# Order of loads, VectorE work and one K unit at the beginning of a cross-attention kernel

### What is the reference?

```python
residual = hidden_states                       # x, 8 x 256 x 256
x = layer_norm(hidden_states, ln1_w, ln1_b)
q = (x @ q_w + q_b)                            # split into 16 heads
k = (encoder_hidden_states @ k_w + k_b)        # ctx, 8 x 1601 x 256
v = (encoder_hidden_states @ v_w + v_b)
scores = jnp.einsum('bhqd,bhkd->bhqk', q, k) * scale
scores = jnp.where(mask, scores, mask_value)
attn = jax.nn.softmax(scores, axis=-1)
out = jnp.einsum('bhqk,bhkd->bhqd', attn, v)
out = out.transpose(0, 2, 1, 3).reshape(B, LQ, D) @ cproj_w + cproj_b
hidden = out + residual
y = layer_norm(hidden, ln2_w, ln2_b)
y = jax.nn.gelu(y @ fc_w + fc_b, approximate=True)
y = y @ proj_w + proj_b
return hidden + y
```

### What does the change do?

On SyncE's queue, the rest of x is loaded right behind the scalar of the mask, the mask is stored later, Q is stored before the fourth K unit, and slot 0 is filled in the order Q, rest of K, mask. On ScalarE's queue the four loads of the next batch's context stand between the zeroing activations. On VectorE the moments and the inverse root of x stand together behind the second K evacuation, the mask rows behind Q, and the first two maxima, and the later two, follow each other without V tiles between. TensorE follows this order, and the first K unit of batch 1 is made before the third maxima instead of in group 0 of the loop.

```diff
--- before.py
+++ after.py
@@ -475,8 +475,7 @@
 
             sp.wait_ge(mask_steps, 3)
             sp.dma_start(some_scr.rearrange("o b -> b o"), some_b[:, 1:2]).then_inc(some_out, 16)
-            sp.wait_ge(mask_steps, 4)
-            sp.dma_start(mask_scr, mk_f).then_inc(mask_out, 16)
+            sp.dma_start(hid[:, 2 * QT:TOK, :], x[2 * QT:TOK].rearrange("n p d -> p n d")).then_inc(xrest_in, 16)
             sp.wait_ge(some_out, 16)
             sp.dma_start(some[:], some_scr[0].partition_broadcast(P)).then_inc(some_in, 16)
             store_k(0, 0, 0)
@@ -485,15 +484,17 @@
             sp.wait_ge(kst_zeroed, SLOTS * NJ)
             k_landed(sp, SOONER)
             fill_sooner(sp)
+            store_q(0)
             store_k(0, 0, 3)
-            store_q(0)
-            sp.wait_ge(mask_out, 16)
-            fill_mask(sp, first, 0, 0)
-            k_landed(sp, CH)
-            fill_k(sp, first, 0, 0, SOON)
+            sp.wait_ge(mask_steps, 4)
+            sp.dma_start(mask_scr, mk_f).then_inc(mask_out, 16)
             sp.wait_ge(pads_set, 3)
             sp.wait_ge(q_out, 32)
             fill_q(sp, first, 0, 0)
+            k_landed(sp, CH)
+            fill_k(sp, first, 0, 0, SOON)
+            sp.wait_ge(mask_out, 16)
+            fill_mask(sp, first, 0, 0)
             for c in range(CH):
                 store_k(0, 1, c)
             first_rows(0, 0)
@@ -713,17 +714,19 @@
             high(2)
             zero(2)
             high(3)
-            for i in range(3, SLOTS * NJ):
-                zero(i)
+            next_ctx(1, 0)
+            zero(3)
+            next_ctx(1, 1)
+            zero(4)
+            next_ctx(1, 2)
+            zero(5)
+            next_ctx(1, 3)
+            zero(6)
+            zero(7)
             act.wait_ge(kst_zeroed, SLOTS * NJ)
             constant_rows(act)
             first_fill(act, 0, 1)
-            next_ctx(1, 0)
-            next_ctx(1, 1)
             first_fill(act, 0, 2)
-            next_ctx(1, 2)
-            next_ctx(1, 3)
-            act.dma_start(hid[:, 2 * QT:TOK, :], x[2 * QT:TOK].rearrange("n p d -> p n d")).then_inc(xrest_in, 16)
             for b in range(B):
                 for n in range(STEPS):
                     if n == 10:
@@ -1020,38 +1023,39 @@
             dve.wait_ge(x_in, 16)
             for n in range(2 * QT):
                 x_stats(n)
-            x_moments(0, 2 * QT, 2 * QT)
-            mask_rows()
             dve.wait_ge(cols_in, 16)
             dve.wait_ge(rows_in, 16)
             k_evac(0, 0, 0)
             head(0)
             head(1)
             k_evac(0, 0, 1)
-            head(2)
+            dve.wait_ge(lo_done, CH)
+            x_moments(0, 2 * QT, 2 * QT)
             dve.wait_ge(ln_steps, XA_VAR)
-            dve.wait_ge(lo_done, CH)
             inverse_root(rs_rows(rs1, 0, 2 * QT), ln_steps, XA_VAR)
             x_normalise(0)
+            head(2)
+            xt_evac(0, 0)
             k_evac(0, 0, 2)
-            xt_evac(0, 0)
             head(3)
+            q_evac(0, 1)
             k_evac(0, 0, 3)
-            q_evac(0, 1)
+            mask_rows()
             nc.vector.memset(mx[:].bitcast(F32), 0.0).then_inc(mx_zeroed, 1)
             head(4)
             for c in range(CH):
+                head(5 + c)
                 k_evac(0, 1, c)
-                head(5 + c)
             nc.vector.memset(good[:], 1.0).then_inc(good_steps, 1)
             nc.vector.memset(SUMS, 0.0).then_inc(o_zeroed, 1)
             nc.vector.memset(att[:], 0.0).then_inc(att_zeroed, 1)
+            head(9)
+            head(10)
             max_evac(0, 0, 0, 0, 0)
-            head(9)
             max_evac(0, 0, 1, 1, 1)
-            head(10)
             head(11)
             head(12)
+            k_evac(1, 0, 0)
             max_evac(0, 1, 0, 2, 0)
             max_evac(0, 1, 1, 3, 1)
 
@@ -1063,7 +1067,7 @@
                     divide(b if s > 0 else b - 1, (s - 1) % SLOTS)
                 if max_of(b, g):
                     max_evac(*max_of(b, g), max_use(b, g), DEEP - 1)
-                if g in K_AT and more:
+                if g in K_AT and more and (b > 0 or g > 0):
                     k_evac(b + 1, *K_AT[g])
                 if g == CPROJ_AT and b > 0:
                     hidden(b - 1, u_use(b, g))
@@ -1360,26 +1364,27 @@
             v_unit(0)
             v_unit(1)
             k_unit(0, 0, 1)
+            k_unit(0, 0, 2)
             v_unit(2)
-            k_unit(0, 0, 2)
             v_unit(3)
+            k_unit(0, 0, 3)
             xt_unit(0, 0)
-            k_unit(0, 0, 3)
             v_unit(4)
             pe.wait_ge(wqc_in, 16)
             q_unit(0, 1)
             for c in range(CH):
+                v_unit(5 + c)
                 k_unit(0, 1, c)
-                v_unit(5 + c)
+            v_unit(9)
+            v_unit(10)
             pe.wait_ge(ones_in, 16 * 6)
             pe.wait_ge(sooner_in, 16 * (PARTS - 1))
             pe.wait_ge(xb_taken, 9)
             max_unit(0, 0, 0, 0)
-            v_unit(9)
             max_unit(0, 0, 1, 1)
-            v_unit(10)
             v_unit(11)
             v_unit(12)
+            k_unit(1, 0, 0)
             pe.wait_ge(peak_taken, 1)
             max_unit(0, 1, 0, 0)
             pe.wait_ge(peak_taken, 2)
```

### What did one profiled run look like?

The page is one execution under the profiler, slowest core; times in us unless marked ns, Lnnn a source line. Parts: engine busy times, 40 slices in busy tenths (PEclk is TensorE's granted clock), DMA queues, the critical chain, the costliest instruction groups (busy, mean ns, idle before and its releaser), DMA issues.

```text
span 696.1 us, 16715 instructions
## 1 busy us (share of the span) xinstructions
PE 659.8 (95%) x7026; PEld 469.7 (67%) x7026; DVE 369.4 (53%) x786; ACT 441.0 (63%) x469; POOL 124.8 (18%) x102
## 2 busy tenths in 40 slices
PE   3858999999999999999999999999999999998997
PEld 3745676666766666667666766766666555797897
DVE  6745655755455445554554455445744331766763
ACT  7204767776777677777767776777677899512320
POOL 7115031203120312031203120312000441011000
PEclk9877999999999999999999999999999999999999
DMA  6689675348544844484548354836453800000001
GB/s 215 165 275 303 235 257 186 130 185 276 166 144 181 272 164 168 170 272 147 182 172 271 132 209 167 269 113 234 138 182 111 310 3 1 1 31 16 16 32 33
DMA packets 51353, 113.76 MB, mean 163 GB/s; under 512 B 6922, under 2 KB 40066, under 8 KB 49994
## 3 DMA queue, kind: packets, MB, share of 16 engines
q1 hardware_dynamic: 39108, 79.50, 33.9%
q10 hardware_dynamic: 12166, 33.15, 13.4%
HBM read 65.30 MB, written 47.06 MB: 161 GB/s over the span
## 4 chain that ended last, share of the span: by engine, by line
PE 84%; ACT 5%; DVE 3%; DMA 3%; SPq 1%; ACTq 1%; issue 1%; DVEq 0%
PE O L1244 27%; PE U L1159 21%; PE S L1237 17%; PE S L1159 5%; ACT pr L655 5%; PE U L1352 3%; PE O L1352 3%; DMA k_scr<-kpart 2%; PE S L1225 2%; PE U L1288 2%; PE U L1214 2%; DVE g_lo L995 1%; DMA cols_s<-in_cols 1%; PE U L1205 1%; SPq L388 1%
## 5 line engine op out<-in xcount | busy, mean ns | idle before, releaser
L655 ACT ACTIVATE pr<-S 128x1024 f32<-128x1024 f32 x416 | 396.2, 1028 | 174.5 <-PE S L1237 138.3
L1244 PE MATMUL O<-pr,vsl 128*17 128x256 f32 x3328 | 211.4, 383 | 0.0
L1237 PEld LDWEIGHTS S<-qst,kst 64*128 64x128 f32 x1664 | 110.1, 186 | 77.0 <-issue 43.4
L1237 PE MATMUL S<-qst,kst 64*128 64x256 f32 x1664 | 147.2, 301 | 5.4 <-ACT pr L655 2.7
L1244 PEld LDWEIGHTS O<-pr,vsl 128*17 128x17 f32 x3328 | 81.6, 97 | 83.9 <-issue 17.2
L867 DVE TENSOR_REDUCE mx<-S 128x4 fp32r<-128x1024 f32 x64 | 77.7, 1216 | 37.8 <-PE S L1225 37.6
L572 POOL CAST c_hi<-cT 128x768 fp32r<-128x768 f32 (+1 forms) x28 | 23.9, 855 | 329.8 <-DMA cT<-in_ctx_t 197.1
L810 DVE TENSOR_SCALAR kpart<-U,cols_s 128x384 fp32r<-128x384 f32 (+1 forms) x60 | 37.6, 626 | 76.7 <-PE U L1159 76.4
L819 DVE TENSOR_TENSOR vsl<-U,rows_s 128x256 f32<-128x256 f32 (+1 forms) x91 | 34.6, 418 | 79.2 <-PE U L1159 79.1
L577 POOL TENSOR_TENSOR c_lo<-cT,c_hi 128x768 fp32r<-128x768 f32 (+1 forms) x32 | 61.7, 1932 | 6.3 <-ACT c_hi L650 4.0
L1159 PE MATMUL U<-c_hi,w_hi 128*128 128x384 f32 (+1 forms) x120 | 48.7, 406 | 12.2 <-POOL c_lo L577 11.7
(11 more groups left out here) (126 smaller groups left out, 807.9 us busy)
## 6 DMA issues: line engine op xcount, KB each, us to landing
kst<-k_scr SPq DMA_DIRECT2D x87, 400.2 KB
k_scr<-kpart SPq DMA_DIRECT2D x48, 384.0 KB, 3.1
v_scr<-vsl ACTq DMA_DIRECT2D x8, 1768.0 KB, 7.1
cT<-in_ctx_t ACTq DMA_DIRECT2D x21, 384.0 KB, 4.5
k_scr<-kpart SPq DMA_DIRECT2D x16, 449.0 KB, 2.9
qst<-q_scr SPq DMA_DIRECT2D x90, 64.0 KB
q_scr<-qpart SPq DMA_DIRECT2D x16, 256.0 KB, 2.6
cT<-in_ctx_t ACTq DMA_DIRECT2D x7, 449.0 KB, 4.2
```

The source lines that it names most:

```text
L655: nc.scalar.activation(pr[:, DEEP * ((GROUPS * b + g) % 2) + i, :], S[:, 2 * i:2 * i + 2, :] .rearrange("p a n -> p (a n)"), ACT.Exp).then ...
L1237: last = nc.tensor.matmul(S[:, 2 * i + g_, j * LQ:(j + 1) * LQ], kst[rows_, s, j, kt * P:(kt + 1) * P], qst[rows_, s, j, :], start=True, s ...
L1244: last = nc.tensor.matmul(O[32 * h:32 * h + VW, 0:LQ], vsl[:, par, s, kt, h * VW:(h + 1) * VW], pr[:, buf, h * LQ:(h + 1) * LQ], start=kt ...
```

### What were the times without the change?

| what | value |
|---|---|
| time, median of 3 runs | 698.83 us (698.27 to 698.98) |
| the profiled execution's own time | 697.91 us |
| its span | 696.1 us |
| mean granted TensorE clock | 0.979 |
| PE busy | 659.8 us (95%) |
| ACT busy | 441.0 us (63%) |
| DVE busy | 369.4 us (53%) |
| POOL busy | 124.8 us (18%) |

### What was predicted before the run?

The prediction took the first 58 us, before the exponentials, as the bound, a later start being paid in full. Its terms summed as 1.8 + 1.8 + 1 + 1 - 0.8 = 4.8 us, giving 694.0 us, range 690.0 to 698.0.

### What happened to the run time?

Run time stayed within half a per cent, down by 0.33%.

| what | before | changed |
|---|---|---|
| time, median of 7 runs each | 698.75 us | 696.06 us (695.11 to 697.28) |
| ratio to before | | 0.9967, 95% interval 0.9957 to 0.9977 |
| the profiled execution's own time | 697.91 us | 695.34 us |
| its span | 696.1 us | 693.6 us |
| mean granted TensorE clock | 0.979 | 0.989 |

The kernel is faster by 0.33%, 2.3 us by the ratio; 4.8 us were forecast. In a later comparison, beside a kernel before of 698.44 us, the changed kernel took 695.52 us. The two clocks in the table are those of the profiled executions alone: the other six of the changed kernel had 0.984 to 0.986, and the kernel before had 0.981 to 0.985 in the later comparisons.

A forecast was written before the change was run, and what follows sets the result against it.

The forecast's parts named there:

- The issues: On ScalarE's queue ahead of the first exponential: issuing two context loads (1.27 us) and the rest of x (0.51 us) is removed, 1.8 us.
- Room in the full stretch: DMA at 341 GB/s during the K stores: two earlier context loads leave, stores and next slot's fill land earlier, 1.5 to 2 us.
- the new fill order: Slot 0's fills: the mask arrives last and the fourth K store goes after Q, a loss of 0 to 1 us.
- Maxima in a row: Ahead of the first scores: maxima without V units between bring their rows earlier by about 1 us, so scores set no new limit.
- The K unit out of the loop: TensorE's loop: a K unit cited at 2.22 us leaves it but stands before the last maxima, counted as 1 us gained.

### Why was the prediction wrong: the direction held, the sum was about double?

The main cause of the gain is that ScalarE's queue no longer issues three loads between its last fill and the first exponential; the main cause of the shortfall is the K unit that was moved out of the loop, counted as a gain of 1 us and in fact a loss of 1.2 us. With only those three issues put behind the exponentials, the first exponential started at 56.61 instead of 58.38 us, and the kernel took 694.62 us beside 698.15 us. The whole change moved it to 56.10 us, 2.28 us earlier, and the span shrank by 2.5 us; the measured gain is 2.3 us.

**The issues, 1.8 us counted: right for the first exponential.** 1.27 + 0.51 us stood in the trace of the kernel before, and the first exponential came 1.77 us earlier when only these issues were moved. That kernel as a whole took 3.5 us less by the medians; its trace, of the slowest of its four runs, shows 2.3 us of that. The Trainium skill, page "DMA: Bandwidth & Descriptors", section "Issuing engines are not separate DMA queues", says that spreading DMAs over engines saves only the sequencer's time to start them, usually small beside the transfer. The traces agree on the size (0.5 to 0.7 us an issue, while the K stores were in flight for over 10 us), but here the engine's own work stood behind those issues.

**Room in the full stretch, 1.5 to 2 us counted for two context loads that leave it, and 0 to 1 us set off for the new fill order: mis-sized, 0.4 us was left of the two.** With the loads alone moved, ScalarE's queue, which waits for the K stores before it fills slot 2, was let go at 49.60 instead of 52.05 us: 2.45 us, where the estimate by bytes was 2.3 us. With the loads and the new order, but the K unit back in the loop, it was let go at 50.4 us, so the order took back 0.8 us; it puts the mask fill last in slot 0. In the changed kernel it was let go at 51.65 us (51.38 us when it was run again), so another 1.0 to 1.25 us came with the moved unit. By what way stays open: the unit runs only from 49.85 us, the first maxima were already 0.7 us later before it, and the four K stores started only 0.24 to 0.29 us later.

**Maxima in a row, 1 us counted: nothing of it reached the end in the changed kernel.** The last maxima were reduced 0.56 us earlier, and the exponentials still waited for ScalarE's queue. The new order, of which the maxima are a part, is not useless: with the loads alone, without that order, the row of maxima landed at 55.8 us and held the first exponential until 56.72 us, although the queue was through at 54.1 us. With loads and order, but the K unit back, the row landed at 53.96 us and the first exponential started at 54.98 us. In one comparison that kernel took 694.00 us and the loads alone 695.50 us, so the order was worth 1.5 us once the loads were moved, while by itself it cost 1.2 us (699.38 beside 698.15 us). No run separates the maxima from the rest of the order.

**The K unit out of the loop, 1 us counted as gain: this step failed, with the wrong sign.** The 2.22 us that the prediction cited for it belong to the second unit, which stays. The moved one ran before at 56.15 to 58.44 us, inside TensorE's wait for the first exponential. With the unit back in the loop and all else as changed, the kernel took 694.33 us beside 695.52 us on the same chip. The traces of these two tell where it went, to the sixth exponential, behind which all traces are alike:

- The first exponential started 0.86 us later in the changed kernel (55.84 for 54.98 us). This goes with the later release of ScalarE's queue that is left open above.
- From there to the maxima of the next slot TensorE needed 3.14 instead of 3.88 us: without the unit it saved only 0.74 us, for it waited instead.
- From these maxima to the sixth exponential the same work took 5.68 instead of 3.87 us, 1.81 us more. The granted clock was 0.50 (1.2 GHz) from 58 to 62 us in the changed kernel, and back at 1.00 (2.4 GHz) from 60 us with the unit back.

Together 0.86 - 0.74 + 1.81 = 1.93 us (64.66 for 62.73 us); the spans differ by 1.6 us and the medians by 1.2 us. With the unit back TensorE had been idle from 50.2 to 54.05 us, and the low stretch began between 52 and 54 us; in the changed kernel it was idle from 51.9 to 54.88 us, still at 1.00, and the low stretch began between 56 and 58 us. That moving the unit shifts the low stretch onto the later work is what both pairs of traces show; why the clock fell at just those times they do not. The Trainium skill, page "TensorE: Matmul & The Clock Gate", part 1, says that the gate sets the clock by how busy TensorE has been recently, at one of two levels, 1.2 or 2.4 GHz; the traces agree, with 0.50 from 54 to 58 us behind that idle time and 1.00 from 60 us behind the work that followed it.

Replaced by what was measured up to the first exponential, the sum is 1.8 us (issues) + 0.4 (net of room and order) + 0 (maxima) + 0.2 (from the first to the sixth exponential and behind it) = 2.4 us, and the span shrank by 2.5 us. Kernel by kernel, by the ratios, the loads alone give 3.1 us where 3.6 were counted; the order on top of them brings it to 4.0 us (ratio 0.9943, 0.9932 to 0.9955), where 0.2 was counted for it; and the moved unit, counted as 1 us more, takes it back to 2.3 to 2.6 us.

### What carries over to other kernels?

A transfer that nobody waits for can still hold an engine's own first work when it is issued from that engine's queue; look for "issue" as what ended an engine's idle time, and move those issues behind or beneath its instructions. That edit alone gave more than the whole change here (694.62 us beside 698.15 us). Before counting a unit as freed, look at when it ran: a row of the same line a few us later is another unit, and one that ran in a wait can cost time when it is moved out of it (1.2 us here). When freed DMA room is counted, follow the queue's order to the transfer that ends the wait, because a new order on that queue can give the room back. And price a reordering with the limit that will be there behind the other edits: the same order cost 1.2 us by itself and gave 1.5 us once the loads were moved.

### What did the runs show of the hardware?

When the low clock comes can be worth as much as the work that is moved: the moved unit is 2.2 us of work at the low clock, and the same stretch of work took 1.81 us more where the granted clock was 0.50 than where it was back at 1.00. The same 24 products with V took 2.26 us in the one and 1.49 us in the other, and the mean granted clock of six runs each was 0.984 to 0.989 against 0.987 to 0.990. ScalarE's queue issued two loads of 1.25 us in all while an exponential of 1.02 us and the next one ran, and the exponentials followed each other without a gap (56.61, 57.53 and 58.43 us), so these issues cost the engine nothing. The early loads stretched the flight of the second K store to 7.56 us (18.63 to 26.19 us), where it took 2.5 us with the new order alone, and slot 0's first fill came at 26.32 instead of 24.30 us; and yet with the loads alone the rest of slot 0 was filled no later than before (34.72 for 35.10 us).
